# Moving layer-0 patch statistics and feed-forward weight splitting to later points of an 8-core early-fusion kernel

### Which function is being tuned?

```python
# image: 5 shifted copies, cut into patches, layernorm over 3840 values, product
normed = (tokens - mean(tokens)) * rsqrt(var(tokens) + eps) * gamma + beta
img = normed @ W + b
# text, for l in range(4)
q, k, v = (heads(h @ W_[l] + b_[l]) for W_, b_ in ((Wq, bq), (Wk, bk), (Wv, bv)))
a = band_attention(q, k, v, mask)                 # 12 heads of 16, 128 tokens
h = layer_norm(h + a @ Wo[l] + bo[l], ...)
f = gelu(h @ W1[l] + b1[l])                       # 192 -> 768
h = layer_norm(h + f @ W2[l] + b2[l], ...)
```

### What does the change do?

On VectorE in layer 0, the two means move from ahead of the loop to behind sequences 1 and 2; the two variances move from layer 0 to the same places of layer 1; the low halves of the first feed-forward weights move one to two sequences later; the low halves of the second layer's attention weights move from the attention part to the end of the feed-forward part. On ScalarE the high halves of the feed-forward weights of layer 0 move from ahead of the loop to behind sequences 0 and 1, the squares from behind sequence 0 into sequence 2, and the attention weights of layer 1 into the feed-forward part. The semaphores of the feed-forward weights now count two steps a layer. GpSimd's image rstd moves from layer 0 to layer 1. No operation is added or dropped.

```diff
--- before.py
+++ after.py
@@ -156,7 +156,7 @@
         if part == 0:
             act.wait_ge(self.ffn_loaded, 16 * self.N_FFN * (l + 1))
             scalar.mul(w[:, 0], self.w1_raw[:, 0], W_SCALE)
-            scalar.mul(w[:, 2], self.w1_raw[:, 1], W_SCALE)
+            scalar.mul(w[:, 2], self.w1_raw[:, 1], W_SCALE).then_inc(self.ffn_high_done, 1)
         else:
             scalar.mul(self.w1_high3[:], self.w1_raw[:, 2], self.low_scale[:, 0:1])
             scalar.mul(self.w2[:, 0], self.w2_raw[:], W_SCALE).then_inc(self.ffn_high_done, 1)
@@ -165,11 +165,13 @@
         vector = self.nc.vector
         w = self.w1[:, l % 2]
         if part == 0:
-            dve.wait_ge(self.ffn_high_done, l + 1)
+            dve.wait_ge(self.ffn_high_done, 2 * l + 1)
             vector.scalar_tensor_tensor(w[:, 1], self.w1_raw[:, 0], W_SCALE, w[:, 0], ALU.mult, ALU.subtract)
         elif part == 1:
-            vector.scalar_tensor_tensor(w[:, 3], self.w1_raw[:, 2], W_SCALE, self.w1_high3[:], ALU.mult, ALU.subtract)
+            dve.wait_ge(self.ffn_high_done, 2 * l + 2)
+            vector.scalar_tensor_tensor(w[:, 3], self.w1_raw[:, 2], W_SCALE, self.w1_high3[:], ALU.mult, ALU.subtract).then_inc(self.ffn_low_done, 1)
         else:
+            dve.wait_ge(self.ffn_high_done, 2 * l + 2)
             vector.scalar_tensor_tensor(self.w2[:, 1], self.w2_raw[:], W_SCALE, self.w2[:, 0], ALU.mult, ALU.subtract).then_inc(self.ffn_low_done, 1)
 
 
@@ -542,7 +544,7 @@
                     weights.load_attn_with_bias(sp, l)
 
                 def load_ffn(l):
-                    sp.wait_ge(weights.ffn_low_done, l)
+                    sp.wait_ge(weights.ffn_low_done, 2 * l)
                     weights.load_ffn(sp, l)
 
                 def load_rows(l):
@@ -718,7 +720,7 @@
                     w1 = weights.w1[:, l % 2]
                     pe.wait_ge(s_xl, ffn_nth(w) + 1)
                     if u == 0 and chunks[0] == 0:
-                        pe.wait_ge(weights.ffn_low_done, l + 1)
+                        pe.wait_ge(weights.ffn_low_done, 2 * l + 1)
                         pe.wait_ge(s_ke, B * (l + 1))
                     elif u < 2:
                         pe.wait_ge(s_exp, 2 * B * (l + 1))
@@ -740,6 +742,7 @@
                     w2 = weights.w2
                     if u == 0:
                         pe.wait_ge(s_oTe, B * (l + 1))
+                        pe.wait_ge(weights.ffn_low_done, 2 * l + 2)
                     elif u == 1:
                         pe.wait_ge(f_g, 2 * w)
                     elif w < L * B - 1:
@@ -935,9 +938,7 @@
                     probabilities(g, 2)
                     if l:
                         act.wait_ge(f_2, B * l)
-                    else:
-                        weights.ffn_high(act, 0, 0)
-                    weights.ffn_high(act, l, 1)
+                        weights.ffn_high(act, l, 1)
                     if l == 1:
                         small.setup_act(act)
                     for u in range(B - 1):
@@ -953,10 +954,12 @@
                             high_qv(g + u + 2)
                         if u == 2 and l < image.N_BATCHES:
                             image.scale(act, l, 0)
+                        if l == 0 and u == 2:
+                            image.squares(act)
                         probabilities(g + u + 1, 2)
-                        if l == 0 and u == 0:
-                            image.squares(act)
-                        if u == (0 if l else 1) and l + 1 < L:
+                        if l == 0 and u < 2:
+                            weights.ffn_high(act, 0, u)
+                        if u == 0 and 0 < l < L - 1:
                             weights.attn_high(act, l + 1)
                         if u == 0 and l == image.N_BATCHES:
                             act.wait_ge(image.multiplied, image.N_BATCHES)
@@ -972,10 +975,14 @@
                     gelu(g + 1)
                     if l < image.N_BATCHES:
                         image.scale(act, l, 1)
-                    if l + 1 < L:
+                    if l == 0:
+                        weights.attn_high(act, 1)
+                    elif l + 1 < L:
                         weights.ffn_high(act, l + 1, 0)
                     x_high(ffn_nth(g + 3))
                     gelu(g + 2)
+                    if l == 0:
+                        weights.ffn_high(act, 1, 0)
                     if l < image.N_BATCHES - 1:
                         ssm_weights.make_high(act, 2 * l + 1)
                     if l + 1 < L:
@@ -1141,8 +1148,6 @@
                     if l:
                         ffn_norm(g - 1)
                     if l == 0:
-                        image.mean(dve, 0)
-                        image.mean(dve, 1)
                         embed.normalised(dve, H, LAST, f_h)
                     if l == 1:
                         small.setup_dve(dve)
@@ -1151,7 +1156,7 @@
                             residual(g + u - 1)
                         negative_max(g + u + 1, 0)
                         negative_max(g + u + 1, 2)
-                        if l == 0 and u:
+                        if l == 1 and u:
                             image.variance(dve, u - 1)
                         if u:
                             residual_stats(g + u - 1)
@@ -1160,28 +1165,34 @@
                             low_k(g + u + 2)
                         else:
                             x_low(ffn_nth(g))
+                        if u and l == 0:
+                            image.mean(dve, u - 1)
                         if u:
                             attention_norm(g + u - 1)
-                        if u == 0:
+                        if u == (0 if l else 1):
                             weights.ffn_low(dve, l, 0)
-                        if u == 1:
+                        if u == 1 and l:
                             weights.ffn_low(dve, l, 2)
                         if u + 3 < B:
                             x_low(attn_nth(g + u + 3))
                         if u + 2 < B:
                             halves_q(g + u + 2)
-                        if u == 0:
+                        if u == (0 if l else 2):
                             weights.ffn_low(dve, l, 1)
+                        if u == 2 and l == 0:
+                            weights.ffn_low(dve, l, 2)
                         if u == 1 and l:
                             ssm_weights.make_low(dve, 2 * l - 1, 0)
                         if u == 2 and l:
                             ssm_weights.make_low(dve, 2 * l - 1, 1)
-                        if u == 2 and l + 1 < L:
+                        if u == 2 and 0 < l < L - 1:
                             weights.attn_low(dve, l + 1, 0)
                     residual(g + LAST - 1)
                     residual_stats(g + LAST - 1)
                     x_low(ffn_nth(g + 1))
-                    if l + 1 < L:
+                    if l == 0:
+                        ssm_weights.make_low(dve, 0, 0)
+                    elif l + 1 < L:
                         weights.attn_low(dve, l + 1, 1)
                     attention_norm(g + LAST - 1)
                     reciprocal(g + LAST)
@@ -1201,14 +1212,19 @@
                     x_low(ffn_nth(g + 3))
                     ffn_norm(g)
                     if l + 1 < L:
-                        ssm_weights.make_low(dve, 2 * l, 0)
+                        ssm_weights.make_low(dve, 2 * l, 0 if l else 1)
                     ffn_residual(g + 1)
                     gelu_low(g + 2)
                     ffn_norm(g + 1)
+                    if l == 0:
+                        weights.attn_low(dve, 1, 0)
                     if l < image.N_BATCHES:
                         image.add(dve, bank[5], l)
                     if l + 1 < L:
-                        ssm_weights.make_low(dve, 2 * l, 1)
+                        if l == 0:
+                            weights.attn_low(dve, 1, 1)
+                        else:
+                            ssm_weights.make_low(dve, 2 * l, 1)
                         x_low(attn_nth(g + B))
                     else:
                         gelu_low(g + 3)
@@ -1294,7 +1310,7 @@
                     h_plus_b2(g + LAST - 1)
                     attention_rstd(g + LAST)
                     h_plus_b2(g + LAST)
-                    if l == 0:
+                    if l == 1:
                         image.row_rstd(pool, half)
                     for u in range(B - 1):
                         ffn_rstd(g + u)
```

### Where does the old version spend its time?

One profiled execution on the slowest core, in us unless ns is written; L12 is line 12 of the kernel. 1 busy time (PEld: TensorE's weight loads), 2 busy tenths in 40 slices (PEclk: granted clock), 3 DMA queues, 4 the chain that ended last, 5 costly groups with the idle time before them and its releaser, 6 DMA issues. The chain is left out here.

```text
span 411.7 us, 10573 instructions; the slowest of 8 cores (399.8 to 411.7 us)
## 1 busy us (share of the span) xinstructions
PE 343.8 (83%) x4071; PEld 260.1 (63%) x4071; DVE 319.8 (78%) x729; ACT 225.9 (55%) x480; POOL 176.5 (43%) x207
## 2 busy tenths in 40 slices
PE   0275587798897998988988979789998999889995
PEld 0264465697665986767976858646665566657663
DVE  3773686779688889788877889878999998868631
ACT  1327286865697684986855865635863333323131
POOL 4231466132655114364115561263276886645500
PEclk9989598989899899998999999989999999989986
DMA  7675998405507608335043003000000000000001
GB/s 165 83 169 109 218 260 212 129 4 145 223 8 208 161 5 245 120 101 154 2 102 61 2 3 102 8 2 1 0 2 0 2 3 0 2 0 2 2 0 51
DMA packets 18708, 31.55 MB, mean 77 GB/s; under 512 B 3274, under 2 KB 12209, under 8 KB 18402
## 3 DMA queue, kind: packets, MB, share of 16 engines
q1 hardware_dynamic: 17982, 29.18, 27.8%
q10 hardware_dynamic: 484, 1.29, 1.3%
q0 software_dynamic: 192, 0.39, 1.0%
HBM read 30.25 MB, written 0.50 MB: 75 GB/s over the span
## 5 line engine op out<-in xcount | busy, mean ns | idle before, releaser
L1263 POOL TENSOR_TENSOR shift<-key_bias,neg_max 128x384 bf16<-128x384 bf16 x64 | 55.7, 901 | 63.7 <-DVE neg_max L1062 63.7
L2130 POOL TENSOR_TENSOR y<-y,products 128x328 f32<-128x328 f32 x48 | 60.6, 1263 | 40.8 <-DVE products L2049 40.2
L1844 ACT ACTIVATE decay<-dt,a_neg 128x326 f32<-128x326 f32 x48 | 27.1, 566 | 50.9 <-DVE factors L2066 50.3
L1563 PE MATMUL quad<-u,wC 128*128 128x328 f16 (+1 forms) x240 | 42.4, 309 | 1.8 <-DVE products L2049 1.7
L2049 DVE TENSOR_TENSOR products<-quad,factors 128x656 f32<-128x656 f32 x45 | 36.8, 817 | 7.9 <-PE quad L1563 7.8
L1563 PE MATMUL quad<-u,wB 128*128 128x328 f16 (+1 forms) x240 | 41.9, 306 | 0.3 <-DVE products L2032 0.3
L2066 DVE TENSOR_TENSOR_SCAN factors<-decay,products 128x328 f32<-128x328 f32 x48 | 40.6, 846 | 0.2 <-ACT decay L1844 0.2
L889 ACT ACTIVATE probsT<-txt_scores 128x768 f32<-128x768 f32 x32 | 26.0, 811 | 19.5 <-PE txt_scores L676 18.4
L1563 PEld LDWEIGHTS quad<-u,wC 128*128 128x128 f16 (+1 forms) x240 | 21.9, 99 | 16.0 <-DVE products L2049 5.4
L1062 DVE TENSOR_REDUCE neg_max<-txt_scores 128x6 f32<-128x768 f32 x32 | 29.0, 948 | 3.5 <-PE txt_scores L659 3.5
L670 PE MATMUL txt_scores<-ident_bf,shift 128*128 128x128 bf16 x192 | 19.3, 228 | 14.6 <-POOL shift L1263 14.4
(11 more groups left out here) (331 smaller groups left out, 880.1 us busy)
## 6 DMA issues: line engine op xcount, KB each, us to landing
w_raw<-in_w SPq DMA_DIRECT2D x12, 192.0 KB
w_raw<-in_w SPq DMA_DIRECT2D x4, 576.0 KB
stage<-in_wB SPq DMA_DIRECT2D x12, 192.0 KB
tok_w<-in_tok_w SPq DMA_DIRECT2D x2, 1152.0 KB, 7.9
stage<-in_wC SPq DMA_DIRECT2D x12, 192.0 KB
w_qkv_raw<-in_wqkv SPq DMA_DIRECT2D x9, 240.0 KB
tok_xT<-in_tok_xT SPq DMA_DIRECT2D x2, 912.0 KB, 9.3
w_raw<-in_w SPq DMA_DIRECT2D x4, 384.0 KB
```

What stands on the lines that cost most here:

```text
L1263: nc.gpsimd.tensor_tensor(shift[:, r], key_bias[:, g % B:g % B + 1, :].to_broadcast([P, 3, S]), neg_max[:, r].unsqueeze(2).to_broadcast([P ...
L1563: last = nc.tensor.matmul(bank[:, 0:W2T], w[0:r, piece, a, at], u16[0:r, j, b, :], start=(k == 0), stop=(k == len(PASSES) - 1))
L1844: nc.scalar.activation(decay[:, n % 2, :, 1:], dt[:, j, segment(n)].rearrange("p (s t) -> p s t", s=2)[:, :, 1:], ACT.Exp, scale=a_neg[:, ...
L2130: nc.gpsimd.tensor_tensor(total, total, cstate_of(m), ALU.add).then_inc(s_acc, 1)
```

### How fast was the old version?

| | us |
|---|---|
| median of the timed runs (lowest) | 413.59 (410.55) |
| profiled execution: its own time / span of its slowest core | 413.5 / 411.7 |
| spans of cores 0 to 7 | 400.1, 411.7, 402.8, 408.7, 407.0, 399.8, 406.1, 402.7 |
| busy on core 1: TensorE / VectorE / ScalarE / GpSimd | 343.8 / 319.8 / 225.9 / 176.5 |
| core 1: first `neg_max` of sequence 1 begins / `tok_acc` copy near the end of layer 0 begins | 42.87 / 91.95 |
| core 5: the same two | 36.39 / 80.89 |

### What happened to the run time?

Change in run time: +2.2%.

The change makes the kernel slower: 420.98 us (median of 5 runs) against 411.02 us, a ratio of 1.0224, 95% interval 1.0177 to 1.0270, so it may be a little less or more than 2%. The ratio leaves out one of the five executions of each kernel, 440.47 us before and 446.71 after, as a slower state comes now and then whatever the kernel. The forecast was 407.5 us, range 401 to 414. It started from 413.59 us, the median of three of the five executions of before.

The account below looks back on a forecast made before the run. The core that starts worst, core 1, was taken to set the time: -9, +2 and +2 make -5 to -6, from 413.6 to 408 us; cores 3, 4 and 6 limit the gain. Forecast 407.5 us, range 401 to 414.

Parts of the forecast that it names:

- The wait for the patch rows and the means ahead of sequence 1 go; core 1 gains 9 us there: VectorE, layer 0, before sequence 1's row maxima: 6.90 us wait and 2.3 us means go, -9 us on core 1.
- The work is only moved, so about 2 us come back: Engines refilled at the new places: sum over engines stays, ScalarE's feed-forward part takes 3 us more; +2 us on core 1.
- VectorE's layer 1 gets 3 us heavier: VectorE's layer 0 gets about 3 us lighter, layer 1 as much heavier; part of the +2 us for refilled engines.
- A new wait of 1 to 4 us, taken as about 2, for the first state-space piece: Before sequence 2's denominators: load issued no earlier, consumer now near 52 us on core 1; 1 to 4 us waiting, +2.
- The later attention weights hold up the queue of loads: Layer 1: rows and weights arrive late, filled VectorE stretches, ending near 418 us; slower by over 2% had chance 0.07.

### Why was the prediction wrong?

The main cause of the measured 2.24% is that the change trades a wait that only some cores have for three costs that nearly all of them pay. Each moved part, put into the kernel before by itself, makes it slower: the feed-forward halves by 0.71% (0.36 to 1.06), the attention weights by 0.71% (0.33 to 1.10), the image statistics, for all that they save at the start, by 0.61% (0.16 to 1.05). That adds up to 2.03%, near the 2.24% (1.77 to 2.70) of the whole. The sum is not the full account, as pairs of parts show in the span of the mean core. Attention weights and feed-forward halves together cost it 5.7 us, where alone they cost 2.7 and 2.9; attention weights and image statistics 6.3, where alone 2.7 and 3.2; but feed-forward halves and image statistics 8.5, where alone 2.9 and 3.2. About 1.1 of those 2.4 us more is seen: with both, the low half of W1 stands behind the second patch mean too, and the stage with the first feed-forward product takes 9.7 us, against 8.6 with the feed-forward halves alone and 6.5 with the image statistics alone.

- **"The wait for the patch rows and the means ahead of sequence 1 go; core 1 gains 9 us there": right for that core, wrong as a measure of the kernel.** The row maxima of sequence 1 came 9.4 us earlier on core 1 (42.87 to 33.43; 7 were forecast) and 1.2 us earlier on core 5 (2 to 3 were forecast). The stage is taken between rows in which VectorE writes the low half of a transposed input (eight for each layer). From the first to the fourth of layer 0, core 1 needed 30.3 us before and 20.5 after. But the mean over the cores fell only from 24.6 to 21.8 (over five kernels of each kind from 23.63 to 22.05), and with the change another core took 26.9. The forecast took the slowest core of one execution for the one that always sets the time; its wait of 6.90 us for the rows stood on core 1, with 1.2 and 0.4 us on two more. The three other slow cores of that execution, 3, 4 and 6, showed TensorE idle for 3.4 to 4.2 us ahead of its 214th product, in the middle of a row of like products. The change does not take such stops away: the core with 26.9 us had one of 3.5 us at the same product.
- **"The work is only moved, so about 2 us come back": the step that failed.** Four stages after the start took 10.4 us more on the mean core (3.3, 4.6, 1.5 and 1.0 us), of which about 1.5 are the late instructions told of below ((13.7 - 2.0) / 8), so this term measured about 9 us. The sum of busy times, which is indeed nearly unchanged (VectorE 319.8 and 320.3 us), says nothing of who waits for the piece at its new place. Before the change the last part of the low half of W1 was ready on core 0 at 41.75 us, 16 us ahead of TensorE's first feed-forward product at 58.12; placed behind the second mean and a norm, it held TensorE up for 3.3 to 5.0 us on every core, against 1.1 to 2.0 before. The forecast did not look for that consumer. Putting the feed-forward halves back brought the wait to 0.6 to 1.4 us and the stage from 9.8 to 6.1 us. The last of the four, 1.0 us over all that follows, was not traced to a cause.
- **"VectorE's layer 1 gets 3 us heavier": seen, but priced at too little.** The stage from the fourth input copy of layer 1 to its first feed-forward copy went from 14.5 us to at least 17.3, the full length of the variances' rows (1.16 + 1.15 + 0.68 us), as they stand between the row maxima and the statistics that others wait for. With the image statistics back its shortest was 14.7. In the stage behind, which is 1.5 us longer on the mean core, TensorE's granted clock was at its lower level (0.50, 1.2 GHz) for 10.1 to 12.7 us on five of the eight cores, where before the change no core had more than 3.4 us of it; with the image statistics back it was at most 3.4 us again. In a trace of the image statistics moved alone twenty products took 2.32 us at that level, in place of 1.30.
- **"A new wait of 1 to 4 us, taken as about 2, for the first state-space piece": priced too high.** In the profiled execution two of the eight cores waited for that load, 1.14 and 0.32 us. On the others, core 1 among them, the split of the piece began straight behind the instruction before it.
- **"The later attention weights hold up the queue of loads", the way named for a slower result, near 418 us: it did come, by another road.** No engine was seen to wait for the weights or rows of layer 1. What came late was TensorE's own next block of instructions, in the burst of loads: idle times of 1.0 to 4.8 us at one and the same instruction, 13.7 us over the eight cores against 2.0 before. In all four kernels with the late attention weights and the queue as it was the sum was 12.0 to 17.0, in the three others with that queue 1.7 to 5.3. With the attention weights moved alone it was 17.0; with only the order of the loads changed on top, it was 0.0, the stage fell from 17.6 to 15.1 us and the mean span of the cores from 406.3 to 404.6 us. In the slowest core's time the step (ratios 1.0071 and 1.0044) is within the intervals.

What stays open: why the feed-forward halves and the image statistics together cost over 1 us more than is accounted for above, and why with the attention weights back the slowest core gained nothing (ratio 1.0233, against 1.0224 of the whole change); why, with the feed-forward halves moved alone, the stage ahead of the first feed-forward copy is 1.3 us longer as well; and why the span of the slowest core stays on average 4 to 7 us above the mean core's in every kernel, when the cores that are slow differ from run to run. For this last the early stops at TensorE's 214th product are a candidate, not a shown cause: the cores with the longest start in four kernels (30.7, 27.4, 26.9 and 26.3 us) had one of 6.9, 5.4, 3.5 and 4.3 us there.

### What carries over to other kernels?

Before a piece of work is moved later, find its first consumer on every other engine and where that consumer stands in time; unchanged busy sums show nothing of that. Where the metric is the slowest of several cores, price a removed wait by its mean over the cores and over more than one execution, since the next core stands right behind. And moving the last reader of a load buffer also moves the loads queued behind it: look at what falls together with them, TensorE's instructions included.

### What did the runs show of the hardware?

- TensorE's instructions come in packets of 16 KB over a DMA queue, 33 in this kernel for 4071 products and 4071 weight loads, so some 250 of them to a packet. During a burst of loads TensorE stood for up to 4.8 us at its 1081st product, and during the loads at the start for up to 6.9 us at the 214th; this is idle time that the profile calls "issue". All 108 such stops of over 0.9 us in ten traces are at five products, whose distances are multiples of 124 within one, and each ended 2.2 to 3.9 us after the start of a packet of that queue. Reordering the loads removed the stop at the 1081st product on all eight cores in two kernels, but not those at the start.
- The lower level of TensorE's clock can stay for most of a stage: behind the later variances 27 of 40 cores had it for 9.6 us or more in a stage of 13 to 15 us, and none of 40 without them for more than 3.4 us.
- A row with "issue" as the releaser can be two things: a wait for a semaphore that the profile does not resolve (the low half of W1, 3.79 us) or missing instructions. The end of another engine's instruction at that very moment tells the first, a stop inside a row of like products the second.
